# Nine early blocks in three groups, slot rows read in five parts, and the first stage's token table scattered to DRAM, in a fused decoder layer on one core

**Profile.** How to read it: one execution, slowest core, us unless ns; L and a number is a source line. 1 busy time by engine, 2 the same in 40 slices (tenths; PEclk the granted TensorE clock), 3 DMA queues, 4 the chain that set the end, 5 groups by cost and what they waited for, 6 DMA issues and landing times.

```text
span 691.3 us, 10490 instructions
## 1 busy us (share of the span) xinstructions
PE 597.3 (86%) x3071; PEld 380.2 (55%) x3071; DVE 439.6 (64%) x855; ACT 336.5 (49%) x539; POOL 247.8 (36%) x253
## 2 busy tenths in 40 slices
PE   2986998998998999999798589779499999999980
PEld 2764876876876655555455345434255555555540
DVE  6788588788698576677577535655056555555540
ACT  3635666666563276666565333334144444444430
POOL 2011111111113144435658465554334344443421
PEclk9999999999899899999899979999699999999995
DMA  8863644854113857788987167644544444444532
GB/s 301 312 236 123 241 163 174 295 203 141 64 61 120 286 188 232 256 259 249 199 205 202 54 155 122 148 95 74 105 81 92 92 92 82 84 85 88 93 46 30
DMA packets 57077, 105.91 MB, mean 153 GB/s; under 512 B 11968, under 2 KB 12096, under 8 KB 57024
## 3 DMA queue, kind: packets, MB, share of 16 engines
q1 hardware_dynamic: 35424, 55.10, 26.0%
q0 software_dynamic: 14208, 35.46, 23.7%
q10 hardware_dynamic: 7392, 14.68, 5.8%
HBM read 75.60 MB, written 29.62 MB: 152 GB/s over the span
## 4 chain that ended last, share of the span: by engine, by line
PE 43%; DVE 19%; DMA 16%; issue 9%; ACT 5%; POOL 4%; SPq 2%; DVEq 0%; POOLq 0%; ACTq 0%
DMA out_rows<-x_rows,row_of_slot 13%; PE bank L693 12%; PE bank L694 12%; PE bank L695 12%; PE bank L850 5%; DVE scan_state L1245 3%; DVE scan_state L1248 2%; DVE scan_input L1239 2%; DVE scan_state L1252 2%; DVE scan_input L1236 2%; DVE mixed_T L1255 2%; ACT sigmoid_o L1064 1%; DMA slots_dram<-slot_row_of_choice,place_of_choice 1%; POOL x_rows L560 1%; DMA x_rows<-x_rows_dram,slot_row_of_block 1%
## 5 line engine op out<-in xcount | busy, mean ns | idle before, releaser
L649 POOL DMA_INDIRECT out_rows<-y_rows,slot_row_of_block x39 | 61.8, 1585 | 122.9 <-PE bank L850 75.0
L1824 DVE SCALAR_TENSOR_TENSOR hidden_T<-hidden,scales_i,hidden_T 128x512 f16<-128x512 f32 x39 | 29.3, 751 | 93.9 <-ACT hidden_T L1188 93.9
L693 PE MATMUL bank<-x_norm_T,attn_w 128*128 128x512 f32 x192 | 76.7, 399 | 7.1 <-ACT g_squared L1072 4.5
L694 PE MATMUL bank<-x_norm_T,attn_w 128*128 128x512 f32 x192 | 75.6, 394 | 0.0
L695 PE MATMUL bank<-x_norm_T,attn_w 128*128 128x512 f32 x192 | 75.4, 393 | 0.0
L1129 ACT ACTIVATE x_T<-bank 128x512 f16<-128x512 f32 x39 | 23.3, 597 | 103.1 <-PE bank L850 103.1
L1182 ACT ACTIVATE hidden<-bank,fc_bias_of_block,undo 128x128 f32<-128x128 f32 x156 | 58.6, 456 | 29.5 <-PE bank L850 29.5
L693 PE MATMUL bank<-expert_w,hidden_T 128*128 x156 | 60.6, 388 | 2.5 <-DVE y_rows L1817 2.5
L695 PE MATMUL bank<-expert_w,hidden_T 128*128 x156 | 60.7, 389 | 0.0
L693 PE MATMUL bank<-expert_w,x_T 128*128 x156 | 60.0, 385 | 0.7 <-DVE x_T L1612 0.7
L694 PE MATMUL bank<-expert_w,hidden_T 128*128 x156 | 60.5, 388 | 0.0
(11 more groups left out here) (278 smaller groups left out, 1390.2 us busy)
## 6 DMA issues: line engine op xcount, KB each, us to landing
to_measure<-in_expert_w ACTq DMA_DIRECT2D x14, 1024.0 KB, 5.3
raw<-in_expert_w SPq DMA_DIRECT2D x10, 1024.0 KB, 9.3
x_rows_dram<-x_norm SPq DMA_DIRECT2D x27, 256.0 KB, 2.3
ctx_stage<-in_expert_w SPq DMA_DIRECT2D x6, 1024.0 KB, 10.2
attn_raw<-in_ctxT SPq DMA_DIRECT2D x4, 1024.0 KB, 13.0
x_residual<-in_x SPq DMA_DIRECT2D x16, 256.0 KB, 4.4
x_rows_dram<-x_residual SPq DMA_DIRECT2D x16, 256.0 KB, 4.3
x_norm<-in_x SPq DMA_DIRECT2D x3, 1024.0 KB, 6.4
```

Of the source, the lines that this page charges most:

```text
L649: pool.indirect_dma_start(out=out, out_offset=bass.IndirectOffsetOnAxis(ap=cols[:, j, 1:2], axis=0), in_=yb[:, j % 2, :], in_offset=None, ...
L693: pe.matmul(dst, lhs_lo, rhs[0], start=(n == 0), stop=False)
L694: pe.matmul(dst, lhs_hi, rhs[0], start=False, stop=False)
L1824: dve.scalar_tensor_tensor(hgT[:, 1, :], hg[:, :], h_scale, hgT[:, 0, :], ALU.mult, ALU.subtract).then_inc(hgT_lo, 1)
```

**Starting point.**

| what | value |
|---|---|
| median of 3 runs | 692.79 us (691.54 to 695.92) |
| the profiled execution: time, span | 693.04 us, 691.3 us |
| granted TensorE clock, mean over the span | 0.948 |
| busy TensorE (matmul) | 597.3 us, 86% |
| busy VectorE | 439.6 us, 64% |
| busy ScalarE | 336.5 us, 49% |
| busy GpSimd | 247.8 us, 36% |
| DMA | 105.91 MB in 57,077 packets, mean 153 GB/s |

**Computes.**

```python
# x: (4, 512, 512); B*S = 2048 tokens of 512 columns
def layer(x, token_ids, ctx, Wi, Wf, Wg, gnorm, Wo, gate_w, fc1_w, fc1_b, fc2_w, fc2_b, alpha):
    h = layernorm(x)                                   # part 1: gated linear recurrence
    gate = sigmoid(h @ Wf.T); i = h @ Wi.T
    o = scan(gate, silu(i) * (1 - gate))               # along the 512 positions of a batch
    g = h @ Wg.T
    x = x + (g * rsqrt(mean(g * g) + eps) * gnorm * silu(o)) @ Wo.T
    h = layernorm(x)                                   # part 2: one of 4 experts, by token id
    e = minimum(token_ids // 6250, 3)
    z = h @ ctx[e].T; x = x + (silu(z) * z) @ ctx[e].T   # each token with its own e
    h = layernorm(x)                                   # part 3: 2 of 8 experts, by a softmax gate
    score, idx = top_k(softmax(h @ gate_w), 2); score /= score.sum()
    y = sum(score[k] * alpha[idx[k]] * (gelu(h @ fc1_w[idx[k]] + fc1_b[idx[k]]) @ fc2_w[idx[k]] + fc2_b[idx[k]])
            for k in range(2))
    return x + y
```

**Patch.** The nine early blocks of stage two go through routing in three groups of three, where there were groups of five and four. The last group's choices, places and shares are made one block of stage three sooner, and the slot table is read in five parts (2, 9, 3, 5 and 20 columns) instead of four (5, 6, 8 and 20). In stage one the one-hot matrices and their 16 matmuls go; GpSimd scatters token numbers to a small table in DRAM in batch 1 with 16 indirect DMAs, and SyncE fills the table first and reads it back once, as 19 x 128 single integers each way. ScalarE normalises the input of batch 1 in place of VectorE, and the list of stage two's experts is made in batch 1 instead of batch 0. In stages two and three some turns of tiles stand elsewhere in the order of TensorE and ScalarE.

```diff
-GROUPS = ((0, 5), (5, 4), (9, 5), (14, 5))
+GROUPS = ((0, 3), (3, 3), (6, 3), (9, 5), (14, 5))
+EARLY_GROUPS = 3
-COLUMNS = (0, 5, EARLY3, EARLY3 + 8, NB3)
+COLUMNS = (0, 2, EARLY3, EARLY3 + 3, EARLY3 + 8, NB3)
...
# SyncE
-            sp.wait_ge(hot2_used, T16)
-            sp.wait_ge(eb2_done, 1)
+            rows2 = table2.rearrange("(c p) w -> p (c w)", p=P)
+            sp.dma_start(rows2, row2[:, 0:NB2], allow_slow_non_contiguous=True).then_inc(table_in, 16)
             for t in range(TB):
                 load_residual(0, t)
             for b in range(1, BATCH):
+                if b == 2:
+                    sp.wait_ge(placed2, 16 * T16)
+                    sp.dma_start(row2[:, 0:NB2], rows2, allow_slow_non_contiguous=True).then_inc(row2_in, 16)
                 store_x1(b - 1, 0)
...
+                if j == EARLY3 - 1:
+                    read_columns(3)
                 early_bias(j)
...
-            read_columns(3)
+            read_columns(4)
# GpSimd
+            def place_rows2(tiles):
+                for t in tiles:
+                    waited()
+                    pool.indirect_dma_start(out=table2, out_offset=bass.IndirectOffsetOnAxis(ap=slot2_i[:, t:t + 1], axis=0),
+                                            in_=tok_row[:, t:t + 1], in_offset=None).then_inc(placed2, 16)
...
                 if b == 0:
                     root1(1)
+                    pool.wait_ge(rstd1, 2)
+                    pool.tensor_tensor(shift[:, :], rstd[:, :], minus_mean[:, :], ALU.mult).then_inc(rstd1, 1)
                 if b == 1:
+                    pool.wait_ge(tables2, 2)
+                    pool.wait_ge(table_in, 32)
+                    place_rows2(range(0, 5))
...
                 add_squares(C * b + 2)
+                if b == 1:
+                    place_rows2(range(5, 11))
...
                 add_squares(C * b + 3)
+                if b == 1:
+                    place_rows2(range(11, T16))
...
-            PLACES2 = {10: (0, 0, 3), 11: (0, 3, 3), 12: (0, 6, 2), 13: (0, 8, 2), 14: (1, 0, 3), 15: (1, 3, 4), 16: (1, 7, 1), 19: (2, 0, 4)}
-            PLACES3 = {0: (2, 4, 3), 1: (2, 7, 3), 5: (3, 0, 3), 6: (3, 3, 3), 7: (3, 6, 4)}
-            EXPS2 = {9: 0, 13: 1, 18: 2}
+            PLACES2 = {8: (0, 0, 3), 9: (0, 3, 3), 11: (1, 0, 3), 12: (1, 3, 3), 14: (2, 0, 3), 15: (2, 3, 3), 19: (3, 0, 4)}
+            PLACES3 = {0: (3, 4, 3), 1: (3, 7, 3), 4: (4, 0, 4), 5: (4, 4, 3), 6: (4, 7, 3)}
+            EXPS2 = {7: 0, 10: 1, 13: 2, 18: 3}
# TensorE
-                    if first(b) and e == 3:
-                        pe.wait_ge(tables2, 2)
-                        for t in range(T16):
-                            pe.matmul(ps_route[:, 0:NB2], onehot2[:, t, :], onehotb2[:, t, :],
-                                      start=(t == 0), stop=(t == T16 - 1)).then_inc(hot2_used, 1)
...
-                if j in (9, 13, 18):
-                    ranks3((9, 13, 18).index(j))
+                if j in (7, 10, 13, 18):
+                    ranks3((7, 10, 13, 18).index(j))
...
-                expert3(ps_o, hgT, E3, experts3[j], between).then_inc(y3_done, 1)
+                expert3(ps_o, hgT, E3, experts3[j], between, 2).then_inc(y3_done, 1)
...
-                if j == 1:
-                    turn_x3(NB2 - 1)
-                if j < 3:
+                if j < 2:
                     logits2(NB2 - 3 + j)
-                if j == 4:
-                    ranks3(3)
+                if j == 3:
+                    ranks3(4)
                 if j + 1 < NB3:
                     turn_in3(j + 1)
                 if j == 0:
                     turn_hidden3(0)
+                    turn_x3(NB2 - 1)
                 else:
                     out3(j - 1, lambda: turn_hidden3(j) if j < NB3 else None)
+                if j == 1:
+                    logits2(NB2 - 1)
# ScalarE
+            def norm_next(tiles):
+                act.wait_ge(rstd1, 3)
+                for t in tiles:
+                    act.activation(xn[:, t, :], xn[:, t, :], ACT.Identity, bias=shift[:, t:t + 1],
+                                   scale=rstd[:, t:t + 1]).then_inc(x_normed, 1)
...
+                    if u in (2, 3):
+                        norm_next((2 * u - 4, 2 * u - 3))
...
                     if b == 2:
+                        act.wait_ge(placed2, 16 * T16)
+                        act.wait_ge(eb2_done, 1)
                         measure(8, E2 + 9)
...
+                if j >= 3:
+                    turn_x3(j - 3)
                 if j + 1 < NB2:
                     turn_in2(j + 1)
                 if 2 <= j < 2 * E3:
                     high_weights(j - 2)
-                if j >= 3:
-                    turn_x3(j - 3)
...
# VectorE, batch 0
-                        norm(1, (0,))
...
-                        norm(1, (1, 2))
-                    if e == 3:
-                        token_rows2()
...
                         slots2()
-                        onehots2()
                     if e == 2:
-                        norm(1, (3,))
                         low_raw(3)
-                        experts_of_blocks2()
...
+                    if e == 3 and b == 1:
+                        experts_of_blocks2()
# VectorE, routing
-                if j in (7, 11, 16):
-                    first_choice((7, 11, 16).index(j))
-                if j in (8, 12, 17):
-                    second_choice((8, 12, 17).index(j))
-                if j in (9, 13, 18):
-                    places((9, 13, 18).index(j))
-                if j in (10, 14, 19):
-                    shares((10, 14, 19).index(j))
-                if j == 14:
+                if j in (8, 11, 14, 19):
+                    shares((8, 11, 14, 19).index(j))
+                if j in (5, 8, 11, 16):
+                    first_choice((5, 8, 11, 16).index(j))
+                if j in (6, 9, 12, 17):
+                    second_choice((6, 9, 12, 17).index(j))
+                if j in (7, 10, 13, 18):
+                    places((7, 10, 13, 18).index(j))
+                if j == 15:
                     early_list()
...
+                if j == 1:
+                    first_choice(4)
                 if j == 2:
-                    first_choice(3)
+                    second_choice(4)
                 if j == 3:
-                    second_choice(3)
+                    places(4)
+                    shares(4)
                 if j == 4:
-                    places(3)
-                    shares(3)
-                if j == 5:
                     late_list()
```

More of the change, by code:

```diff
@@ L72, in decoder_layer @@
     minus_half = at(d, "minus_half", [P, TB], f32)
-    spare_row = at(d, "spare_row", [P, 1], f32)
-    tok1 = at(r2, "token_number", [P, T16], f32)
+    tok_row = at(r2, "row_of_token", [P, T16], i32)
     gn = at(d, "gnorm_column", [P, C], f32)
@@ L93, in decoder_layer @@
     rank2 = at(r2, "rank2", [P, E2, T16], f32)
-    slot2 = at(r2, "slot2", [P, 2, T16], f32)
-    slot2_i = at(r2, "slot2_i", [P, 3, T16], i32)
+    slot2 = at(r2, "slot2", [P, T16], f32)
+    slot2_i = at(r2, "slot2_i", [P, T16], i32)
+    after2 = at(r2, "block_masks2", [P, NB2, 2 * E2 - 1], f32)
+    isearly2 = at(r2, "early_token2", [P, E2, T16], f32)
     cnt = at(d, "counts", [P, E3], f32)
@@ L104, in decoder_layer @@
     vb3 = at(d, "column_of_block3", [P, NB3], i32)
-    tokv2 = at(d, "token_of_slot2", [P, NB2], f32)
-    pad2 = at(r2, "pad2", [P, NB2], f32)
     row2 = at(d, "row_of_slot2", [P, NB2 + 3], i32)
@@ L138, in decoder_layer @@
     rstd = at(d, "rstd", [P, TB], f32)
+    minus_mean = at(r2, "minus_mean", [P, TB], f32)
+    shift = at(r2, "minus_mean_rstd", [P, TB], f32)
     bnx = at(d, "bn_stats_x1", [P, TB, 6], f32)
@@ L193, in decoder_layer @@
     oT = at(b1, "mixed_T", [P, 2, C, SEQ], f32r)
-    XRES = top[b1]
     xres = at(b1, "x_residual", [P, TB, D], f32)
@@ L203, in xs @@
         return xs_first[:, t % 2, :] if b < 2 else xn[:, t, :]
[L205 to L208, removed]
     b2 = (REG_C + 32768, REG_A, "ctx_act")
@@ L240, in decoder_layer @@
     x3_rows = nc.dram_tensor("x3_rows_dram", [NB2 * P, D], f32, kind="Internal").ap()
+    table2 = nc.dram_tensor("rows2_dram", [NB2 * P, 1], i32, kind="Internal").ap()
     table = nc.dram_tensor("slots_dram", [TABLE + P * (1 + TOPK * (NB2 - EARLY)), 3], i32, kind="Internal").ap()
@@ L273, in decoder_layer @@
         chain = sem("route_step")
-        tables2 = sem("masks2_then_onehots2"); rank2_done = sem("rank2_done")
+        tables2 = sem("masks2_then_slots2")
         eb2_done = sem("eb2_done")
-        hot2_used = sem("hot2_used"); row2_done = sem("row2_done")
+        placed2 = sem("rows_placed2"); row2_in = sem("row2_in")
         table_set = sem("table_set"); table_in = sem("table_in"); rows_set = sem("rows_set")
@@ L431, in _ @@
             sp.wait_ge(ss_done, BATCH)
-            sp.wait_ge(table_in, 16)
+            sp.wait_ge(table_in, 32)
             sp.dma_start(raw_of[0][:, :, :], matrix(0)).then_inc(wraw_in[0], 16)
@@ L512, in _ @@
```

(59 more changed lines are left out.)

**Predicted.** TensorE was taken to bound the kernel wherever it has data, so gains come from its gaps: 17 + 5 - 4 = 18 us, giving 675 us, range 663 to 686 us.

**After the run.** New time over old: 1.0065, so slower.

The changed kernel took 695.24 us (median of 20 runs), the kernel before 690.91 us (20 runs): 1.0065 times the time before, 95% interval 1.0041 to 1.0088. That is about 4.5 us slower, where 18 us faster was forecast. The profiled execution took 694.47 us, its span is 692.8 us.

The account below looks back on a forecast made before the run.

Parts of the forecast that it names:

- The two gaps of stage three: Stage three: TensorE's two waits for gathered rows, 18.0 us, close; with clock up to 22 us, 17 counted.
- one more routing group: Stage two: an extra routing group on VectorE costs about 2 us.
- Batch 0 without one-hots and normalisation on VectorE: Stage one, batch 0: about 5 of 9 us go once VectorE is rid of both jobs.
- stage one's own terms, 5 - 2 us: Stage one: 5 us gained in batch 0, about 2 us lost to five scatters ahead of the root.
- The last five scatters in front of the root: Stage one: scatters ahead of the root that the next boundary needs cost about 2 us.
- 17 + 5 - 4 = 18 us: Whole kernel: stage three's waits 17, batch 0 5, less 4 for scatters and extra routing group; 675 us.
- the slow side: Token table's single integers hold up residual and input loads about 31 us each way, half showing: 706 us; slower 0.05.

Follow-up runs that it names:

- the routing half of the change alone: Kernel before with its first stage kept, one-hots included, and the change's stages two and three: 0.9725 of the time before, 676.92 against 696.56 us.

**Why the prediction was wrong.**

*The main cause.* Filling the token table and scattering into it writes single integers beside each other in DRAM. While those writes are under way, loads on all queues land late, and two batch boundaries wait for them: the 256 KB residual loads (the rows of x to which a batch's output is added) around the second boundary took 22.6 us (median) against 4.3 us before. Shown by one edit: with the same 4-byte writes, as many of them, placed 256 bytes apart, these loads took 4.2 us and the kernel 0.9628 of the time before (0.957 to 0.9686) instead of 1.0065. For it the table is 64 times as large, and the index and the steps of fill and read-back are multiplied by 64; nothing else was changed. The 1 MB input load of the second boundary was not itself slower than with the integers apart (12.2 and 12.9 us); it started late, at 149.43 us instead of 124.57.

The loss is about 30 us by these two ratios, which were not taken side by side, and 20 to 23 us by a mark inside the traces. The mark is the start (us) of GpSimd's last addition of squares in each batch of stage one:

| kernel | batch 0 | batch 1 | batch 2 | batch 3 |
|---|---|---|---|---|
| before | 66.50 | 119.01 | 170.39 | 223.47 |
| changed | 60.99 | 122.83 | 192.25 | 243.73 |
| changed, fill written as 19 rows of 512 bytes | 61.81 | 113.64 | 184.32 | 237.42 |
| changed, table rows of 256 bytes | 62.00 | 113.86 | 170.54 | 223.66 |
| changed, integers 256 bytes apart | 60.96 | 113.24 | 169.91 | 220.46 |
| first stage of before, stages two and three as changed | 65.63 | 116.58 | 167.95 | 221.03 |

The first and the last row have the same first stage and end it 2.4 us apart, so differences of 2 or 3 us between two executions decide nothing.

*The two gaps of stage three: right, some 4 us low.* The prediction gave 17 us for waits that close when fewer columns are read and the last group is placed sooner, less 2 us for one more routing group. With this half of the change alone the kernel took 0.9725 of the time before, 19 us less, and TensorE's wait for gathered rows fell from 18.0 to 3.6 us. No run separates the fewer columns from the earlier placing, or prices the extra group.

*Batch 0 without one-hots and normalisation on VectorE: right for batch 0, but the lead does not last.* 5 us were forecast; the mark of batch 0 came 5.5 us earlier, and TensorE's sums of squares behind it 7.8 us earlier. In the changed kernel that lead was lost at the next boundary, where the residual had not landed: VectorE waited 8.9 us for it. With the stall gone the lead is still 5.2 and 5.8 us at the end of batch 1 (rows of 256 bytes, integers apart), but at the end of batch 2 the first of them is 0.2 us late and the second 0.5 us early. So by the mark stage one's own terms, 5 - 2 us, came to about nothing.

*The last five scatters in front of the root: low.* GpSimd's reciprocal square root, which scales the finished batch at the second boundary, stands behind them, and 2 us were forecast. With table rows of 256 bytes, where the stall is gone, TensorE's longest wait there for the residual sum that needs this root is 3.0 us. That the scatters cost the whole lead of 5 us is not shown: no run moved them.

*The step that failed* is the sum itself, "17 + 5 - 4 = 18 us": it holds no term for the token table's DMAs. They stood only in the sentence on the slow side, with 31 us each way, half of it showing, and a chance of 0.05. That sentence named the right transfer and the right victims, the loads behind it. But its price came from reading a column of the slot table, and reading was harmless: the read-back of all 2,432 integers landed in 3.7 us. It was the writes. The fill cost about 10 us by the ratios (writing it as 19 rows of 512 bytes brought 1.0065 to 0.9922) and 6 us by the mark; the 16 scatters, which the sum counted only as GpSimd's time to issue, cost about 20 us by the ratios (from there to 0.9628 with the integers apart) and 14 to 17 us by the mark. That fill and scatters come near the 31 us priced for writing and reading is luck. A step that is feasible, has a price larger than the whole expected gain, and rests on no row for that kind of transfer deserves more than 0.05.

*Waiting in order was a minor part.* SyncE and ScalarE waited 17.6 and 15.2 us for the scatters. With both waits taken out of the way the kernel took 0.9986 of the time before, some 5 us less than with them, and the mark did not move (243.98 against 243.73 us); the input load that started earlier took 26.3 us to land.

The Trainium skill, "DMA: Bandwidth & Descriptors", section "Issuing engines are not separate DMA queues", says that DMAs of all issuing engines run on the same 16 engines and interleave. The trace agrees: ScalarE's 1 MB loads, on a queue of their own, landed in a median of 9.8 us in the stalled stretch of the changed kernel, and of 21.7 us where the two waits were out of the way, against 5.4 us in the kernel before.

The Trainium skill, "DMA: Bandwidth & Descriptors", section "Specifications", gives 512 bytes as the least transfer for full rate and says that below it the DMA engine does read-modify-write. By size alone the spaced and the packed integers would be equally slow; scatters of them landed in 4.0 and 13.5 us (median), so size alone was not the price.

*Open.* Which distance is enough lies between 4 and 256 bytes and was not tried. Spacing the integers also starts each of them at a multiple of 256 bytes of the table, and no run separates the distance from that. What in the memory path does the stalling was not tried either. With table rows of 256 bytes the kernel took 1.1% less than with the routing half of the change alone (0.9619 against 0.9725 of the time before), though both profiled executions have nearly the same span (670.4 and 671.5 us) and the mark shows no gain of the first stage; where the 1.1% comes from is not shown.

**What to carry to other kernels.**

When a small table goes through DRAM, price its writes apart from its reads, and lay its entries apart, or write whole rows: with entries 256 bytes apart the late landings of the residual loads at the second boundary were gone (4.2 us, and 4.3 us in the kernel before). Look at what stands behind such a transfer in the queue, and beside it on other queues, not at its own bytes: a table of 9.5 KB held up loads of 256 KB and 1 MB. A gain and a loss of 20 us each can hide in a ratio of 1.0065, so follow a mark inside the work from trace to trace before calling a change neutral.

**What was unexpected of the hardware.**

Writes of 4 bytes side by side in DRAM were slow in landing and held up others: 16.7 us for 2,432 of them in one DMA, a median of 13.5 us for 128 of them in an indirect DMA, and 8 GB/s over 8.2 us for all queues together, with 1 MB and 256 KB loads outstanding. Apart by 256 bytes the same writes took 8.6 and 4.0 us. Writes of 256 bytes each, 64 times the data, took 4.0 us (median) as well. Reading the packed integers back took 3.7 us. A scatter into the slot table, whose rows are of 12 bytes, landed in 5.62 us in the changed kernel's chain of waits, though they too are small; why they fare better was not tried.
